# VectorE's order in the attention sweep, the score sweep and the separate counting: slot additions between other operations, register loads split from their use

**Profile.** The page is one execution under the profiler, slowest core; times in us unless marked ns, Lnnn a source line. Parts: engine busy times, 40 slices in busy tenths (PEclk is TensorE's granted clock), DMA queues, the critical chain, the costliest instruction groups (busy, mean ns, idle before and its releaser), DMA issues. The chain is left out here.

```text
span 6677.2 us, 101303 instructions
## 1 busy us (share of the span) xinstructions
PE 4744.8 (71%) x23608; PEld 3974.5 (60%) x23609; DVE 3973.0 (60%) x9155; ACT 2029.1 (30%) x3608; POOL 2611.4 (39%) x2520
## 2 busy tenths in 40 slices
PE   4466666665546566665543676449999999999997
PEld 2255555553234444444312565349999999999987
DVE  5377777775446666666666777754444465444443
ACT  0122222221123333333442000124444443334332
POOL 0366666661046666666200000014444444334432
PEclk7788888887866666666556656569999999999999
DMA  0333333331135555555310333233334444323332
GB/s 19 98 102 102 101 102 101 103 102 47 52 115 152 150 153 151 151 151 151 100 60 18 97 94 96 71 123 141 147 137 151 149 161 144 115 107 145 128 133 79
DMA packets 539821, 751.09 MB, mean 112 GB/s; under 512 B 57983, under 2 KB 437278, under 8 KB 539614
## 3 DMA queue, kind: packets, MB, share of 16 engines
q1 hardware_dynamic: 456382, 517.43, 23.1%
q0 software_dynamic: 83232, 231.06, 12.5%
HBM read 586.87 MB, written 161.41 MB: 112 GB/s over the span
## 5 line engine op out<-in xcount | busy, mean ns | idle before, releaser
L2029 PE MATMUL ps<-moving,parts 128*128 128x384 f32 (+1 forms) x11662 | 2024.0, 332 | 78.8 <-POOL moving L1967 41.9
L528 POOL DMA_INDIRECT arena<-table_kv,arena x1664 | 1643.4, 988 | 997.8 <-issue 414.8
L2029 PEld LDWEIGHTS ps<-moving,parts 128*128 128x128 f32 x11662 | 1960.4, 189 | 111.5 <-issue 42.2
L1967 POOL CAST moving<-counts 128x1152 fp32r<-128x1152 uint8 (+1 forms) x833 | 945.8, 1135 | 2450.2 <-PE ps L2029 1246.3
L2092 ACT ACTIVATE moving<-counts 128x1152 fp32r<-128x1152 uint8 (+1 forms) x714 | 727.4, 1024 | 907.9 <-PE ps L2029 898.4
L2235 DVE CAST moving<-counts 128x1152 fp32r<-128x1152 uint8 (+1 forms) x476 | 620.2, 1303 | 630.0 <-PE ps L2029 629.9
L291 ACT ACTIVATE counted<-ps 128x392 uint8<-128x392 f32 x1568 | 726.2, 498 | 462.0 <-PE ps L282 273.0
L282 PE MATMUL ps<-by_place,by_lo 128*128 128x392 bf16 x1568 | 632.5, 526 | 156.5 <-DVE by_place L252 137.4
L272 DVE TENSOR_TENSOR slots<-slots,counted 128x196 uint16 x1568 | 408.2, 260 | 512.6 <-issue 343.6
L814 PE MATMUL ps<-ident,arena 128*128 128x128 f32 x832 | 198.0, 382 | 535.3 <-DVE arena L540 278.1
L642 PE MATMUL ps<-arena 128*128 x1680 | 300.4, 334 | 373.9 <-issue 210.6
(11 more groups left out here) (291 smaller groups left out, 4604.7 us busy)
## 6 DMA issues: line engine op xcount, KB each, us to landing
counts<-adjacency SPq DMA_DIRECT2D x105, 2352.0 KB, 8.5
adjacency<-slots SPq DMA_DIRECT2D x784, 98.0 KB
edge_values<-arena SPq DMA_DIRECT2D x208, 256.0 KB
arena<-edge_values SPq DMA_DIRECT2D x208, 256.0 KB, 3.1
arena<-table_kv,arena POOLq DMA_INDIRECT x1664
counts<-adjacency SPq DMA_DIRECT2D x14, 1568.0 KB, 6.4
table_kv<-arena POOLq DMA_DIRECT2D x14, 896.0 KB, 4.8
rest<-table_norm SPq DMA_DIRECT2D x60, 192.0 KB, 5.7
```

Source lines behind the costliest of these rows:

```text
L528: pool.indirect_dma_start(m.ring4[r][:, k * 2 * D:(k + 1) * 2 * D], None, table, bass.IndirectOffsetOnAxis(m.src[:, j * HALF + k:j * HALF ...
L1967: pool.tensor_copy(to, of).then_inc(by_pool, 1)
L2029: mm = pe.matmul(m.bank(g % 2, n * P), d.parts[SOURCE[u]][:, s + q, t_, :], moving[:, q * n * P:(q + 1) * n * P], start=(s + q == 0 and t_ ...
```

**Starting point.**

| | before |
|---|---|
| median of 3 runs | 6680.84 us |
| profiled execution, its own time | 6678.98 us |
| profiled execution, span | 6677.2 us |
| VectorE busy over the span | 3973.0 us (60%) |
| TensorE busy over the span | 4744.8 us (71%) |
| stretch 300 to 1580 us (attention sweep): PE, DVE, ACT, POOL busy | 866.96, 958.83, 337.21, 776.74 of 1280 us, granted clock 0.84 |
| stretch 1930 to 3240 us (score sweep) | 780.69, 833.68, 506.56, 804.89 of 1310 us, granted clock 0.63 |
| stretch 3260 to 3530 us (separate counting) | 124.92, 183.62, 130.19, 0.00 of 270 us, granted clock 0.51 |

**Computes.**

```python
# layer 0: attention over the edges, 8 heads of 16
score = einsum('ehd,ehd->eh', K[src], Q[dst]) / sqrt(16)
s = exp(clip(score, -5, 5))[:, :, None]
wV = segment_sum(V[src] * s, dst, num_segments=N)
z = segment_sum(s, dst, num_segments=N)
# layer 1: softmax attention, 4 heads of 32
score = einsum('ehc,ehc->eh', q[dst], k[src]) / sqrt(32)
p = exp(score - segment_max(score, dst)[dst])
out = segment_sum(v[src] * p / segment_sum(p, dst)[dst], dst)
# layers 2 and 3: four GCN and two GIN steps, all of the form
agg = segment_sum(h[src], dst, num_segments=N)
```

**Modification.** In all three stages the four slot additions of a group no longer stand one behind the other. The one-hot matrices of the counting become two functions, and `ct.to` is split into `ct.load`, which reads the registers, and `ct.at`, which makes the addresses. In the attention sweep an even half puts additions 2 and 3 of the previous group around the second one-hot matrix, and loads the next addresses behind them; an odd half puts addition 0 between the product and the reduction, where block addition 0 stood, and the block additions each one place later. Block addresses are loaded behind the weighting. In the score sweep the four additions of the previous group stand one each ahead of the hits, the second one-hot matrix, the product and the reduction, and the loads behind the reduction. In the separate counting the second one-hot matrix is cut in two, with additions between, and the registers are two sets.

```diff
@@ -236,21 +236,29 @@
                         "hot product moved added stored0 stored1 stored2 stored3".split()]
         self.hot, self.product, self.moved, self.added, *self.stored = self.signals
 
-    def to(self, engine, regs, c):
+    def load(self, engine, regs, c):
 
         engine.load(regs[:HALF], self.tables[0:1, ds(c * HALF, HALF)])
         engine.load(regs[HALF:], self.tables[32:33, ds(c * HALF, HALF)])
+
+    def at(self, engine, regs):
+
         at = [engine.snap(r, min_val=0, max_val=RING * WIDE // 2) for r in regs]
         return at[:HALF], at[HALF:]
 
 
-def count_hot(dve, ct, c, r):
+def count_lo(dve, ct, c, r):
 
 
     wait(dve, ct.product, (c - 1) * HALF)
     dve.tensor_tensor(ct.by_lo[:, r % 2], ct.fours[:, 0:P, :], copies(ct.lo[:, ds(c * HALF, HALF)], 1, P), ALU.is_equal)
-    dve.tensor_tensor(ct.by_place[:, r % 2], ct.fours, copies(ct.place[:, ds(c * HALF, HALF)], 1, WIDE),
-                      ALU.is_equal).then_inc(ct.hot, 1)
+
+
+def count_place(dve, ct, c, r, first=0, last=WIDE):
+
+    n = slice(first, last)
+    return dve.tensor_tensor(ct.by_place[:, r % 2, n], ct.fours[:, n], copies(ct.place[:, ds(c * HALF, HALF)], 1, last - first),
+                             ALU.is_equal)
 
 
 def count_stored(dve, ct, c, r):
@@ -701,9 +709,11 @@
 
             def half(i, j, h, r, c, first=False):
 
-
+                rows = m.ring4[r].rearrange("p (k n) -> p k n", k=HALF)
+                prod = m.prod[:, :].rearrange("p (k n) -> p k n", k=HALF)
                 if not first:
-                    at = load_blocks(dve, regs, m, (j - 1) * HALF)
+                    at = [dve.snap(x, min_val=0, max_val=BLOCKS - 1) for x in regs]
+                    to, of = ct.at(dve, count_regs)
 
                 def add(k):
                     if first:
@@ -714,49 +724,56 @@
                     dve.tensor_tensor(to, to, summed(k), ALU.add).then_inc(added, 1)
 
                 if r % 2 == 0:
-                    count_hot(dve, ct, c + 1, r // 2 + 1)
+                    count_lo(dve, ct, c + 1, r // 2 + 1)
+                    if not first:
+                        count_add(dve, ct, c - 1, r // 2 + 1, 2, to, of)
+                    count_place(dve, ct, c + 1, r // 2 + 1).then_inc(ct.hot, 1)
+                    if not first:
+                        count_add(dve, ct, c - 1, r // 2 + 1, 3, to, of)
+                    ct.load(dve, count_regs, c)
                 else:
                     count_stored(dve, ct, c, r // 2)
-                if not first:
-                    to_count, of_count = ct.to(dve, count_regs, c if r % 2 else c - 1)
-                rows = m.ring4[r].rearrange("p (k n) -> p k n", k=HALF)
                 dve.wait_ge(q_ready, j + 1)
                 dve.wait_ge(gathered[r], before + 64 * i + 64)
-                prod = m.prod[:, :].rearrange("p (k n) -> p k n", k=HALF)
                 dve.tensor_tensor(prod, rows[:, :, 0:D],
                                   m.bank(6 + h).rearrange("p (k n) -> p k n", k=HALF), ALU.mult).then_inc(multiplied, 1)
-                add(0)
+                if r % 2:
+                    count_add(dve, ct, c, r // 2, 0, to, of)
+                else:
+                    add(0)
                 dve.wait_ge(multiplied, j + 1)
                 dve.tensor_reduce(raw[:, h], m.prod[:, :].rearrange("p (n c) -> p n c", c=C0), AX.X, ALU.add).then_inc(reduced, 1)
-                add(1)
+                add(0 if r % 2 else 1)
                 dve.wait_ge(reduced, j + 1)
 
                 lim = 5.0 * float(C0) ** 0.5
                 dve.tensor_scalar(raw[:, h], raw[:, h], lim, -lim, ALU.min, ALU.max).then_inc(clipped, 1)
-                add(2)
+                add(1 if r % 2 else 2)
                 wait(dve, used, j * HALF)
                 hits4(dve, m, (r + 2) % 4, (j + 2) * HALF).then_inc(hit_ready, 1)
-                add(3)
-                if not first:
-                    for k in (0, 1) if r % 2 else (2, 3):
-                        count_add(dve, ct, c if r % 2 else c - 1, r // 2 if r % 2 else r // 2 + 1, k, to_count, of_count)
+                add(2 if r % 2 else 3)
+                if r % 2:
+                    count_add(dve, ct, c, r // 2, 1, to, of)
+                    add(3)
                 dve.wait_ge(weights_ready, j + 1)
                 dve.tensor_tensor(m.msg[:, h, :, 0:D].rearrange("p k (n c) -> p k n c", c=C0),
                                   rows[:, :, D:2 * D].rearrange("p k (n c) -> p k n c", c=C0),
                                   copies(m.msg[:, h, :, D:D + H0], 3, C0), ALU.mult).then_inc(weighted, 1)
+                dve.load(regs, m.block[0:1, ds(j * HALF, HALF)])
 
             hits4(dve, m, 0, 0).then_inc(hit_ready, 1)
             hits4(dve, m, 1, HALF).then_inc(hit_ready, 1)
-            count_hot(dve, ct, 0, 0)
+            count_lo(dve, ct, 0, 0)
+            count_place(dve, ct, 0, 0).then_inc(ct.hot, 1)
             half(0, 0, 0, 0, 0, True)
             for j in range(1, RINGS):
                 half(0, j, j % 2, j, j // 2)
             with dve.Fori(1, 2 * TURNS // RINGS) as i:
                 for r in range(RINGS):
                     half(i, RINGS * i + r, r % 2, r, RINGS // 2 * i + r // 2)
-            to_count, of_count = ct.to(dve, count_regs, AT_GROUPS - 1)
+            to, of = ct.at(dve, count_regs)
             for k in (2, 3):
-                count_add(dve, ct, AT_GROUPS - 1, AT_GROUPS - 1, k, to_count, of_count)
+                count_add(dve, ct, AT_GROUPS - 1, AT_GROUPS - 1, k, to, of)
             at = load_blocks(dve, regs, m, (2 * TURNS - 1) * HALF)
             for k in range(HALF):
                 to = m.sums[:, ds(at[k] * A0, A0)]
@@ -850,26 +867,34 @@
 
             count_regs = registers(nc, dve, "sc1ct", 2 * HALF)
 
-            def counts(c, r):
-                to, of = ct.to(dve, count_regs, c)
-                count_stored(dve, ct, c, r)
-                for k in range(HALF):
-                    count_add(dve, ct, c, r, k, to, of)
-
             def half(i, j, r):
-                count_hot(dve, ct, j + (AT_GROUPS + 1), r + 1)
+                c = j + AT_GROUPS
+                first = isinstance(j, int) and j == 0
+
+                def count(k):
+                    if not first:
+                        count_add(dve, ct, c - 1, r + 3, k, to, of)
+
+                if not first:
+                    to, of = ct.at(dve, count_regs)
+                    count_stored(dve, ct, c - 1, r + 3)
+                count_lo(dve, ct, c + 1, r + 1)
+                count(0)
                 wait(dve, turned, j)
                 hits(dve, m, (r + 1) % 2, (j + 1) * HALF).then_inc(hit_ready, 1)
+                count(1)
+                count_place(dve, ct, c + 1, r + 1).then_inc(ct.hot, 1)
+                count(2)
                 dve.wait_ge(q_ready, j + 1)
                 dve.wait_ge(gathered[r], before + 64 * i + 64)
                 wait(dve, reduced, j)
                 dve.tensor_tensor(prod, m.ring4[r].rearrange("p (k n) -> p k n", k=HALF)[:, :, 0:D],
                                   m.bank(6 + r % 2).rearrange("p (k n) -> p k n", k=HALF), ALU.mult).then_inc(multiplied, 1)
+                count(3)
                 dve.wait_ge(multiplied, j + 1)
                 dve.tensor_reduce(m.score[:, ds(j * HALF * H1, HALF * H1)],
                                   m.prod[:, :].rearrange("p (n c) -> p n c", c=C1), AX.X, ALU.add).then_inc(reduced, 1)
-                if not (isinstance(j, int) and j == 0):
-                    counts(j + (AT_GROUPS - 1), r + 3)
+                ct.load(dve, count_regs, c)
 
             hits(dve, m, 0, 0).then_inc(hit_ready, 1)
             for r in range(RINGS):
@@ -878,7 +903,11 @@
                 for r in range(RINGS):
                     half(i, RINGS * i + r, r)
 
-            counts(AT_GROUPS + SC_GROUPS - 1, 3)
+            last = AT_GROUPS + SC_GROUPS - 1
+            to, of = ct.at(dve, count_regs)
+            count_stored(dve, ct, last, last)
+            for k in range(HALF):
+                count_add(dve, ct, last, last, k, to, of)
             dve.memset(m.score[:, STEPS * H1:SC], 0.0).then_inc(reduced, 1)
 
 
@@ -1714,16 +1743,26 @@
 
         @block.vector
         def _(dve):
-            regs = registers(nc, dve, "cedve", 2 * HALF)
+            sets = [registers(nc, dve, f"cedve{k}", 2 * HALF) for k in range(2)]
 
             def group(c, r, last=False):
+
+                to, of = ct.at(dve, sets[r % 2])
+                count_stored(dve, ct, c, r)
                 if not last:
-                    count_hot(dve, ct, c + 1, r + 1)
-                to, of = ct.to(dve, regs, c)
-                count_stored(dve, ct, c, r)
-                for k in range(HALF):
-                    count_add(dve, ct, c, r, k, to, of)
-
+                    count_lo(dve, ct, c + 1, r + 1)
+                count_add(dve, ct, c, r, 0, to, of)
+                if not last:
+                    count_place(dve, ct, c + 1, r + 1, 0, WIDE // 2)
```

(9 more changed lines are left out.)

**Predicted.** VectorE was taken to set the pace, in the attention sweep only together with TensorE. Savings of 30 us (attention sweep), 52 us (score sweep) and 8 us (separate counting), 90 us off 6681, gave 6591 us, range 6500 to 6675 us.

**Outcome.** New time over old: 1.0094, so slower.

The changed kernel takes 6742.63 us (median of 7 runs) against 6679.32 us (8 runs) for the kernel before: ratio 1.0094, 95% interval 1.0082 to 1.0105, so 63 us slower. One of the seven executions took 8249.99 us at a granted clock of 0.54; it is a slow one, and the ratio leaves it out.

What follows compares the result with a forecast made beforehand.

Steps and rivals of the forecast that it cites:

- The odd half was to be 0.8 us shorter: Attention sweep: taking the reduction from behind block addition 0 and closing two gaps between slot additions saves 0.8 us per odd half.
- a fixed 3.88 us: Attention sweep, odd half: from the hits' end TensorE turns, counts and sums; block addition 0 starts 3.88 us later regardless of VectorE.
- The even half was to be 0.5 us longer: Attention sweep: addition 2 waits for ScalarE's move, addition 3 and two register loads precede the product; 0.5 us more.
- 0.3 us less were forecast: Attention sweep: net of odd and even halves, 0.3 us less in each of 104 pairs, 30 us.
- The score sweep was to give 52 us: Score sweep: weaving in four additions removes gaps, some 0.7 us per half; capped, 0.25 us taken in 208 halves, 52 us.
- The prediction's reason for a cap, GpSimd's gathers: Score sweep: GpSimd's gathers and the stores cap part of the gain, so 0.25 us per half was taken.
- The separate counting was to give 8 us: Separate counting: three gaps of 0.22 us and 0.30 us of loads can go, less cover; 0.1 us in 80 groups.
- The slower case of the prediction: All three stages: loads block VectorE's program, giving 6780 us; slower by over 0.2% had chance 0.12.

**Why the prediction was wrong.**

The prediction was 6591 us with a range to 6675 us; the kernel took 6742.63 us, 0.94% more than before instead of 1.3% less.

**The main cause.** In the attention sweep VectorE and TensorE take turns, and the change shortened VectorE's share where TensorE could not follow and lengthened it where TensorE had to wait. With the whole attention sweep put back to the old order the kernel came to 1.0041 times the kernel before instead of 1.0094, 36 us of the 63 us; the other 27 us lie in the score sweep, below. Putting back only the even halves (slot additions 2 and 3 behind the block additions, the loads ahead of the wait) gave the same, 1.0040. Moving only the two register loads away from the place ahead of the product gave 1.0055, 26 us. Two such ratios can be told apart to about 13 us (an estimate from their intervals). So the loss of this sweep is what was put between the wait for TensorE's counting products and the product, 0.64 us in each even half (1.27 to 1.91 us), and most of the 36 us hangs on the loads; the two slot additions there are worth 10 us, by the sweeps with the loads moved (1353.5 us) and with all of the even half put back (1343.6 us) on one chip.

**The odd half was to be 0.8 us shorter.** Its loads and its reduction were taken out from ahead of and behind the first block addition. For VectorE it was 1.15 us shorter (6.18 to 5.03 us), more than priced. That this would shorten the pair of halves was the step that failed, together with the wait in the even half that it left out. TensorE's period for that half is 6.2 us in all six attention sweeps compared. Before it was 2.52 us from the sums done, through the query products and a short wait, to the turn of the next hits, and 3.66 us from there through counting to the next sums done; after it was 2.23 and 3.98 us. The wait for VectorE had been only some 0.3 us, and the second part grew by as much. A lower clock did not do that: from the first query product to the sums done it took 5.14 us at a mean granted clock of 0.83 before and 5.17 us at 0.90 after, behind 1.04 us from the last sums to that product in both. TensorE's own program fills about 6.2 us in that half.

When VectorE brought its hits 1 us sooner, TensorE took them up 0.76 us after their end and not 0.23 us. The prediction had the chain from the hits through TensorE to the block addition, as a fixed 3.88 us, but not that TensorE has work of its own ahead of it. Behind the hits of an odd half the sums were done after 4.74 us instead of 3.89 us. With the odd halves put back to the old order the kernel was slower still, 1.0115, so the new order of the odd halves was worth at most some 14 us (the intervals of 1.0115 and 1.0094 overlap), not the 83 us that 0.8 us in 104 pairs would be. With the even halves in the old order it was worth nothing that the times show, 1.0040 against 1.0041.

**The even half was to be 0.5 us longer.** It was 1.49 us longer (6.42 to 7.91 us): the wait ahead of the first one-hot matrix grew by 1.26 us, the chain behind it by 0.64 us, and the other parts fell by 0.4 us. The prediction priced the additions and loads, about rightly, and left out the wait, though it stood in the profile of before as a wait of `by_lo` for the counting products: 48.5 us in 1100 us in the trace that the prediction was read from, 53.4 us before and 169.0 us after in two traces from one chip. Net of both halves the pair grew by 0.34 us where 0.3 us less were forecast.

The Trainium skill, Perfetto Trace Analysis, section Optimization Strategy under Identifying Performance Opportunities, says to find the gaps of the limiting engine and then which semaphore ends them. This trace agrees, with an addition: the largest gap (102.5 us, the loads) was ended by no semaphore, and a second one of about 0.5 us, for TensorE's sums, stood behind it, so closing the first moved the wait and did not remove it.

**The clock went along.** The view of stretches from 400 to 1500 us, of the kernel before and then of the changed sweep on the same chip (busy us of PE, PEld, DVE, ACT and POOL, granted clock, DMA share, GB/s):

```profile
400.00:1500.00 1100.00, 755.44 (x3838) 596.26 (x3836) 811.41 (x2092) 285.09 (x699) 678.07 (x698) 0.81 0.35 99
```

```profile
400.00:1500.00 1100.00, 730.64 (x3737) 614.12 (x3736) 781.56 (x2040) 282.11 (x680) 667.38 (x680) 0.77 0.33 97
```

The granted clock alternates between 1.2 and 2.4 GHz, and its mean fell from 0.81 to 0.77 of the full one. TensorE's two periods became more uneven (6.42 and 6.18 us before, 6.73 and 6.22 us after). The sweep with the even halves put back stood at 0.81 again, as the old sweep on that chip did. The Trainium skill, Perfetto Trace Analysis, section Matmul Optimizations, says that TensorE scales its power with its use and that matmuls should run back to back; here TensorE's busy time and the mean clock fell together in these two views, but with the even halves put back it was busy for 726.34 us, less still, at 0.81, so these traces bear it out only in part. What part of the 36 us is the clock's was not separated from the chain.

**The score sweep was to give 52 us.** It cost 27 us: with the old score sweep alone in the changed kernel the ratio was 1.0054, 0.40% less. VectorE did get through an undisturbed half faster: the median from product to product is 5.1 us against 6.2 us in the kernel before. But more than one half in four now takes 8 us or more (60 of 207, 19 before), and the mean did not fall: 6.67 us before, 6.72 us in the trace of the changed kernel and 6.83 to 6.89 us in four more traces of the new order. The waits of VectorE from 2000 to 3200 us, before and then changed (the traces from two chips):

```profile
DVE slots L272 <- issue: 270.4, 420, 2.6
DVE slots L272 <- ACT counted L291: 48.4, 214, 0.8
DVE arena L866 <- remote: 33.3, 43, 3.2
```

```profile
DVE arena L891 <- remote: 199.0, 62, 6.7
DVE by_lo L254 <- issue: 83.7, 94, 2.9
DVE slots L280 <- issue: 60.7, 88, 2.1
DVE by_lo L254 <- PE ps L290: 50.8, 64, 1.6
DVE by_lo L254 <- remote: 45.8, 23, 3.5
```

("remote" means that a signal ended the wait for which the view names no instruction.) The 270 us ahead of the slot additions turned into 199 us ahead of the product and 180 us ahead of `by_lo`. The prediction's reason for a cap, GpSimd's gathers, doesn't hold: by the order of the packets in their queue the rows of a half lay in the ring 35 us or more before the product used them, in the old and the new order alike. What is late is TensorE. A long half of the kernel after:

```profile
2513.08 1.15 PE L839 MATMUL ps<-arena 128*128 x8
2519.87 0.69 DVE L891 TENSOR_TENSOR arena<-arena,ps 128x512 f32<-128x512 f32 x1 [1.96 <-remote]
```

The query products (L839) were issued from 2513.08 on, and their signal came at 2519.85, just ahead of the product. In the five traces of the new order that signal came within 0.15 us of the product in 49 to 58 of the 54 to 62 halves of 8 us or more, in the three of the old order in 2 to 6 of 17 to 19. ScalarE's copy of the turned hits waits in the same way: it starts 0.46 us (median) behind the start of the last turn in the old order and 1.8 to 3.1 us behind it in the new one, with its own program unchanged. Control instructions of VectorE that last over 0.5 us add up to 40 to 78 us in 1150 us of the old order and to 132 to 170 us of the new. All this was read, not tested: why TensorE finishes late there, and whether the new order causes the long control instructions or only meets them, stays open.

**The separate counting was to give 8 us.** It gave 2.3 us (267.2 to 264.9 us): the loads behind the short addition 2 leave 0.81 us of idle time in each group, about what the gaps between the additions gave.

**The slower case of the prediction**, 6780 us, had loads that block VectorE's program, and for the attention sweep that was the right mechanism with a wrong size: moving them took 0.33 us from the chain of an even half, not 1.0 us. It took the score sweep to stay as it was, where 27 us were lost, and the separate counting to lose 40 us, where 2 us were won.

**What to carry to other kernels.**

Where two engines take turns, find for each how long its own round is without the other before pricing a shorter order: here TensorE's period was 6.18 us with only some 0.3 us of waiting in it, so a VectorE half of 5.03 us had nowhere to go. Behind a wait for another engine put only what the other engine waits for next; register loads and additions for another purpose belong ahead of that wait, and here moving the loads alone brought 26 us. A sum of idle time (102.5 us of loads) is worth at most what is left when the waits right behind it are taken off.

**What the runs showed of the hardware that was not expected.**

- A pair of register loads from SBUF held VectorE's program for about 1.1 us (records of 0.34 us each), and a second register set is enough to move them under a wait.
- The kernel before took 6679.32, 6709.14 and 6719.65 us in three sets of runs, each with a range of at most 18 us (ten more runs beside the second set lay between 6690.33 and 6728.24 us); its attention sweep alone took 1317.9 us at a granted clock of 0.85 in the trace of the first set and 1346.2 us at 0.81 in that of the second.
- In the score sweep control instructions of VectorE and SyncE, which mostly last under 0.1 us, repeatedly last about 0.7 us; on SyncE 256 of 2038 in 1150 us of the kernel before did so.
- In the separate counting, at a granted clock of 0.50, ScalarE's moves of the products of one group start 0.38 us apart. In the score sweep of the changed kernel 98 of 624 such steps last 0.65 to 0.9 us and 44 last 1.3 to 1.7 us, at mean granted clocks of 0.77 and 0.67, so it is not the granted clock alone that sets how fast the products arrive. Where the timeline names what ended such a wait, it is TensorE's product or a signal without a named instruction; what slows TensorE there is not shown.
